# A macaron block on eight cores: the fixed orders of TensorE, ScalarE, VectorE and GpSimd laid anew

**Profiler page.** One profiled execution on the slowest core, in us unless ns is written; L12 is line 12 of the kernel. 1 busy time (PEld: TensorE's weight loads), 2 busy tenths in 40 slices (PEclk: granted clock), 3 DMA queues, 4 the chain that ended last, 5 costly groups with the idle time before them and its releaser, 6 DMA issues.

```text
span 235.9 us, 4046 instructions; the slowest of 8 cores (232.9 to 235.9 us)
## 1 busy us (share of the span) xinstructions
PE 217.3 (92%) x1480; PEld 190.1 (81%) x1480; DVE 165.0 (70%) x382; ACT 109.2 (46%) x220; POOL 76.5 (32%) x66
## 2 busy tenths in 40 slices
PE   7698599979999999999999999868999988999995
PEld 2577599879999989998889999645676766888884
DVE  2389677967877887867577767869994887435451
ACT  3465646645324157357384132362688932321321
POOL 8336729777500532222220522302030103053220
PEclk9769799999999999999999999999999999999999
DMA  6899995000000000000001000000000000000000
GB/s 135 268 325 304 321 321 178 1 0 3 0 0 3 0 1 3 0 3 0 0 3 44 3 3 1 0 0 3 0 0 0 4 0 0 3 0 0 0 26 22
DMA packets 5492, 11.67 MB, mean 49 GB/s; under 512 B 736, under 2 KB 2144, under 8 KB 5472
## 3 DMA queue, kind: packets, MB, share of 16 engines
q1 hardware_dynamic: 5040, 11.14, 15.5%
q10 hardware_dynamic: 432, 0.26, 0.4%
HBM read 11.14 MB, written 0.26 MB: 48 GB/s over the span
## 4 chain that ended last, share of the span: by engine, by line
PE 74%; DVE 15%; DVEq 3%; ACT 3%; issue 3%; DMA 1%; ACTq 0%
PE g_ps L441 5%; PE acc L512 4%; PE g_ps L443 4%; PE g_ps L442 4%; PE acc L513 4%; PE acc L514 4%; PE bank L422 3%; PE bank L609 3%; PE acc L632 3%; PE t_ps L422 2%; PE acc L633 2%; PE acc L459 2%; PE acc L461 2%; PE acc L460 2%; PE u_ps L441 2%
## 5 line engine op out<-in xcount | busy, mean ns | idle before, releaser
L1007 POOL TENSOR_TENSOR hid<-hid,R 128x512 f32<-128x512 f32 x12 | 16.0, 1334 | 70.7 <-DVE hid L813 56.3
L992 POOL TENSOR_TENSOR w_lo<-w_in,w_hi 128x768 fp32r<-128x768 f32 x17 | 31.8, 1887 | 16.3 <-ACT w_hi L648 16.3
L441 PE MATMUL g_ps<-xt_hi,w_hi 128*128 128x256 f32 (+1 forms) x98 | 29.4, 300 | 3.0 <-DVE hid L788 3.0
L442 PE MATMUL g_ps<-xt_lo,w_hi 128*128 128x256 f32 (+1 forms) x98 | 28.0, 286 | 0.0
L443 PE MATMUL g_ps<-xt_hi,w_lo 128*128 128x256 f32 (+1 forms) x98 | 28.0, 286 | 0.0
L512 PE MATMUL acc<-w_hi,h_hi 128*128 128x256 f32 x96 | 27.8, 289 | 0.0
L648 ACT ACTIVATE h_hi<-t_ps 128x512 fp32r<-128x512 f32 x24 | 14.4, 599 | 28.1 <-DVE t_ps L804 11.8
L513 PE MATMUL acc<-w_lo,h_hi 128*128 128x256 f32 x96 | 27.1, 283 | 0.0
L514 PE MATMUL acc<-w_hi,h_lo 128*128 128x256 f32 x96 | 27.0, 281 | 0.0
L999 POOL TENSOR_TENSOR hid<-hid,spread 128x512 f32<-128x512 f32 x12 | 16.3, 1363 | 32.7 <-DVE hid L788 32.7
L666 ACT ACTIVATE hid<-g_ps 128x512 f32<-128x512 f32 x24 | 14.4, 601 | 23.9 <-PE g_ps L443 23.8
(11 more groups left out here) (164 smaller groups left out, 621.7 us busy)
## 6 DMA issues: line engine op xcount, KB each, us to landing
w_in<-in_w SPq DMA_DIRECT2D x23, 384.0 KB, 14.5
X<-in_x SPq DMA_DIRECT2D x3, 128.0 KB, 9.3
w_in<-in_w SPq DMA_DIRECT2D x3, 128.0 KB, 4.6
qkv_in<-in_qkv SPq DMA_DIRECT2D x1, 384.0 KB, 15.4
proj_in<-in_proj SPq DMA_DIRECT2D x1, 256.0 KB, 15.2
mask<-in_mask SPq DMA_DIRECT2D x1, 256.0 KB, 2.6
out_y<-X SPq DMA_DIRECT2D x2, 128.0 KB, 1.7
X<-in_x ACTq DMA_DIRECT2D x1, 128.0 KB, 3.7
```

The source lines that it names most:

```text
L441: nc.tensor.matmul(dst, hi, xt_hi[:, c, cols], start=(c == 0), stop=False)
L442: nc.tensor.matmul(dst, hi, xt_lo[:, c, cols], start=False, stop=False)
L992: tt(w_lo[:, p, :], w_in[:, p, :], w_hi[:, p, :].bitcast(F32), ALU.subtract).then_inc(split_rest, 1)
```

**Old kernel.**

| what | before |
|---|---|
| median of 3 executions | 236.88 us (236.82 to 237.13) |
| profiled execution, its own time | 237.67 us |
| its span on the slowest core (the others from 232.9) | 235.9 us |
| TensorE busy | 217.3 us (92%) |
| VectorE busy | 165.0 us (70%) |
| ScalarE busy | 109.2 us (46%) |
| GpSimd busy | 76.5 us (32%) |
| granted TensorE clock, mean of a core | 0.977 to 0.985 |

**Task.**

```python
def _L0_ffn_ref(x):                       # 32 experts of 96, top 8, T x 256
    probs = softmax(x @ gate_w.T)
    top_vals, top_idx = top_k(probs, 8)
    routing = zeros.at[arange(T)[:, None], top_idx].set(top_vals / sum(top_vals))
    g, u = einsum("th,eih->eti", x, Wg), einsum("th,eih->eti", x, Wu)
    out = einsum("eti,ehi->eth", silu(g) * u, Wd)
    return einsum("te,eth->th", routing, out)

def _L0_attn_ref(x):                      # 16 heads of 16, 4 key heads
    q, k = rope(x @ Wq), rope(x @ Wk);  v = x @ Wv
    return (causal_softmax(q @ k.T / 4) @ v) @ Wproj

x = x + 0.5 * _L0_ffn_ref(layernorm(x))   # x is 4 x 512 x 256
x = x + _L0_attn_ref(layernorm(x))
x = x + 0.5 * _L0_ffn_ref(layernorm(x))
```

**Patch.** Only the four lists change. All steps stay, each once; most keep their neighbourhood and move by one to a few places. Both versions have 18 products of zeros (`warm` 0 to 17). Before, 11 stand ahead of the first `turn`, one between the first and the second, and six behind; after, 15 stand ahead of the first, none between the two, and three behind. The beginnings of the lists:

```diff
 PE_ORDER = [
     ("warm", 0), ... ("warm", 10),
-    ("turn", "1", 0), ("warm", 11), ("turn", "1", 1), ("part", 0), ("warm", 12), ("logits", 0), ("warm", 13), ("part", 1), ("warm", 14), ("warm", 15),
-    ("G", 0), ("part up",), ("U", 0), ("warm", 16), ("G", 1), ("warm", 17), ("spread", 0), ("U", 1), ("G", 2), ("U", 2), ("D", 0), ("G", 3), ("D", 1),
+    ("warm", 11), ("warm", 12), ("warm", 13), ("warm", 14), ("turn", "1", 0), ("turn", "1", 1), ("warm", 15), ("warm", 16), ("part", 0), ("warm", 17),
+    ("logits", 0), ("part", 1), ("part up",), ("G", 0), ("U", 0), ("spread", 0), ("G", 1), ("U", 1), ("G", 2), ("D", 0), ("U", 2), ("G", 3), ("U", 3),
 ACT_ORDER = [
-    ("first hi", 0), ("turn", "1", 0), ("turn", "1", 1), ("whole", "1", 0), ("whole", "1", 1), ("first hi", 1), ("split hi", 1), ("tops", 0),
-    ("split hi", 2), ("first hi", 2), ("split hi", 3), ("tanh", 0), ("split hi", 4), ("split hi", 5), ("tanh", 1), ("spread", 0), ("split hi", 6),
+    ("first hi", 0), ("first hi", 1), ("turn", "1", 0), ("whole", "1", 0), ("first hi", 2), ("turn", "1", 1), ("whole", "1", 1), ("split hi", 1),
+    ("split hi", 2), ("tops", 0), ("split hi", 3), ("tanh", 0), ("split hi", 4), ("split hi", 5), ("spread", 0), ("tanh", 1), ("hi it", 0),
 DVE_ORDER = [
-    ("stats", "1", 0), ("stats", "1", 1), ("norm", "1", 0), ("turn", "1", 0), ("norm", "1", 1), ("turn", "1", 1), ("tops", 0), ("split lo", 1),
-    ("route", 0), ("split lo", 2), ("gate it", 0), ("up it", 0), ("split lo", 4), ("gate it", 1), ("weigh it", 0), ("up it", 1), ("split lo", 6),
+    ("stats", "1", 0), ("stats", "1", 1), ("norm", "1", 0), ("norm", "1", 1), ("turn", "1", 0), ("turn", "1", 1), ("tops", 0), ("split lo", 1),
+    ("route", 0), ("split lo", 2), ("gate it", 0), ("up it", 0), ("split lo", 4), ("weigh it", 0), ("gate it", 1), ("up it", 1), ("lo it", 0),
 POOL_ORDER = [
-    ("stats", "1", 0), ("first lo", 0), ("stats", "1", 1), ("first lo", 1), ("pool lo", 3), ("pool lo", 5), ("first lo", 2), ("pool lo", 7),
+    ("stats", "1", 0), ("stats", "1", 1), ("first lo", 0), ("first lo", 1), ("pool lo", 3), ("pool lo", 5), ("first lo", 2), ("pool lo", 7),
...
```

More of the change, by code:

```diff
@@ L79 @@
     ("warm", 0), ("warm", 1), ("warm", 2), ("warm", 3), ("warm", 4), ("warm", 5), ("warm", 6), ("warm", 7), ("warm", 8), ("warm", 9), ("warm", 10),
-    ("turn", "1", 0), ("warm", 11), ("turn", "1", 1), ("part", 0), ("warm", 12), ("logits", 0), ("warm", 13), ("part", 1), ("warm", 14), ("warm", 15),
[11 rows of a table removed]
-    ("begin gate", 0), ("logit", "2", 1), ("D", 21), ("gate", 0), ("D", 22), ("D", 23), ("begin gate", 1), ("begin up", 0), ("gate", 1), ("up", 0),
[8 rows of a table removed]
-    ("st", 2, 3, 2), ("av", 2, 2, 3), ("av", 2, 3, 0), ("hidden", 3), ("st", 2, 3, 3), ("begin gate", 5), ("gate", 5), ("back", 2, 0),
@@ L102 @@
[L102 to L105, removed]
@@ L106 @@
-    ("begin up", 8), ("up", 8), ("begin gate", 10), ("down", 6), ("begin up", 9), ("up", 9), ("hidden", 8), ("gate", 10), ("begin up", 10),
-    ("begin down", 7), ("down", 7), ("hidden", 9), ("up", 10), ("begin down", 8), ("begin gate", 11), ("gate", 11), ("hidden", 10), ("down", 8),
-    ("begin up", 11), ("up", 11), ("begin down", 9), ("down", 9), ("hidden", 11), ("begin down", 10), ("down", 10), ("begin down", 11), ("down", 11),
+    ("warm", 11), ("warm", 12), ("warm", 13), ("warm", 14), ("turn", "1", 0), ("turn", "1", 1), ("warm", 15), ("warm", 16), ("part", 0), ("warm", 17),
[12 rows of a table added]
@@ new lines @@
+    ("begin gate", 1), ("gate", 1), ("up", 0), ("turn", "a", 2), ("turn", "a", 3), ("qkv", 2), ("begin up", 1), ("hidden", 0), ("up", 1), ("qkv", 3),
[9 rows of a table added]
+    ("proj", 2), ("begin up", 5), ("hidden", 4), ("begin down", 3), ("down", 3), ("turn", "2", 2), ("up", 5), ("begin gate", 6), ("logit", "2", 2),
+    ("gate", 6), ("begin down", 4), ("hidden", 5), ("begin up", 6), ("begin gate", 7), ("gate", 7), ("up", 6), ("down", 4), ("begin gate", 8),
+    ("gate", 8), ("begin up", 7), ("hidden", 6), ("up", 7), ("begin down", 5), ("down", 5), ("begin up", 8), ("begin gate", 9), ("hidden", 7),
@@ L109 @@
+    ("gate", 9), ("begin down", 6), ("up", 8), ("down", 6), ("begin down", 7), ("begin up", 9), ("up", 9), ("begin gate", 10), ("gate", 10),
+    ("hidden", 8), ("begin up", 10), ("up", 10), ("down", 7), ("begin gate", 11), ("hidden", 9), ("gate", 11), ("begin down", 8), ("down", 8),
+    ("hidden", 10), ("begin up", 11), ("up", 11), ("begin down", 9), ("down", 9), ("hidden", 11), ("begin down", 10), ("down", 10),
+    ("begin down", 11), ("down", 11),
 ]
 ACT_ORDER = [
-    ("first hi", 0), ("turn", "1", 0), ("turn", "1", 1), ("whole", "1", 0), ("whole", "1", 1), ("first hi", 1), ("split hi", 1), ("tops", 0),
@@ L113 @@
-    ("split hi", 2), ("first hi", 2), ("split hi", 3), ("tanh", 0), ("split hi", 4), ("split hi", 5), ("tanh", 1), ("spread", 0), ("split hi", 6),
[6 rows of a table removed]
-    ("ksplit", 0), ("hi it", 13), ("qkv", 1), ("tanh", 15), ("split hi", 25), ("kt", 0), ("qsplit", 1, 0), ("qsplit", 1, 1), ("ksplit", 1),
[4 rows of a table removed]
-    ("gate", 0), ("top", "2", 1), ("gate", 1), ("turn", "a", 2), ("turn", "a", 3), ("qkv", 2), ("hidden", 0), ("qsplit", 2, 0), ("ksplit", 2),
[3 rows of a table removed]
-    ("e", 2, 3, 1), ("e", 2, 3, 2), ("e", 2, 3, 3), ("hidden", 3), ("gather", 2, 1), ("turn", "y", 2), ("gate", 5), ("hidden", 4), ("turn", "2", 2),
@@ L130 @@
-    ("whole", "2", 2), ("gate", 6), ("top", "2", 2), ("hidden", 5), ("gate", 7), ("gate", 8), ("hidden", 6), ("gate", 9), ("hidden", 7),
-    ("hidden", 8), ("gate", 10), ("hidden", 9), ("gate", 11), ("hidden", 10), ("hidden", 11),
+    ("first hi", 0), ("first hi", 1), ("turn", "1", 0), ("whole", "1", 0), ("first hi", 2), ("turn", "1", 1), ("whole", "1", 1), ("split hi", 1),
+    ("split hi", 2), ("tops", 0), ("split hi", 3), ("tanh", 0), ("split hi", 4), ("split hi", 5), ("spread", 0), ("tanh", 1), ("hi it", 0),
[6 rows of a table added]
@@ new lines @@
+    ("qkv", 0), ("ksplit", 0), ("hi it", 13), ("qkv", 1), ("kt", 0), ("ksplit", 1), ("qsplit", 1, 0), ("tanh", 15), ("qsplit", 1, 1), ("hi it", 14),
[4 rows of a table added]
+    ("gate", 0), ("top", "2", 1), ("gate", 1), ("turn", "a", 2), ("turn", "a", 3), ("qkv", 2), ("ksplit", 2), ("hidden", 0), ("qkv", 3),
[4 rows of a table added]
+    ("turn", "2", 2), ("whole", "2", 2), ("gate", 6), ("top", "2", 2), ("hidden", 5), ("gate", 7), ("hidden", 6), ("gate", 8), ("hidden", 7),
+    ("gate", 9), ("hidden", 8), ("gate", 10), ("hidden", 9), ("gate", 11), ("hidden", 10), ("hidden", 11),
@@ L132 @@
 ]
 DVE_ORDER = [
-    ("stats", "1", 0), ("stats", "1", 1), ("norm", "1", 0), ("turn", "1", 0), ("norm", "1", 1), ("turn", "1", 1), ("tops", 0), ("split lo", 1),
[17 rows of a table removed]
-    ("stats", "a", 2), ("stats", "a", 3), ("norm", "a", 2), ("up", 0), ("norm", "a", 3), ("turn", "a", 2), ("turn", "a", 3), ("gated", 1), ("qkv", 2),
[9 rows of a table removed]
+    ("stats", "1", 0), ("stats", "1", 1), ("norm", "1", 0), ("norm", "1", 1), ("turn", "1", 0), ("turn", "1", 1), ("tops", 0), ("split lo", 1),
[17 rows of a table added]
+    ("stats", "a", 2), ("add", 1, 3), ("stats", "a", 3), ("norm", "a", 2), ("norm", "a", 3), ("turn", "a", 2), ("gated", 1), ("up", 0),
@@ L163 @@
+    ("turn", "a", 3), ("qkv", 2), ("ksplit", 2), ("qkv", 3), ("qsplit", 2, 0), ("ksplit", 3), ("h lo", 0), ("up", 1), ("qsplit", 2, 1), ("gated", 2),
[8 rows of a table added]
 ]
 POOL_ORDER = [
[4 rows of a table removed]
[4 rows of a table added]
     ("gate it", 18), ("gate it", 19), ("gate it", 20), ("stats", "2", 1), ("gate it", 21), ("gate it", 22), ("gate it", 23), ("weigh", 0),
```

**Outcome.** Faster: a run takes 0.94% less time than it did.

| what | before | after |
|---|---|---|
| median | 237.00 us (236.82 to 237.39, 4 executions) | 234.94 us (234.39 to 235.22, 4 executions) |
| ratio of the times, 95% interval | 1 | 0.9906 (0.989 to 0.9921) |
| profiled execution, its own time | 237.67 us | 235.0 us |
| its span on the slowest core | 235.9 us | 233.2 us |
| TensorE busy | 217.3 us (92%) | 216.9 us (93%) |

The change makes the kernel 0.94% faster, 2.1 us.

A forecast was written before the change was run, and what follows sets the result against it. TensorE, busy 92% of the span, was taken to bound the kernel. 236.9 us less 0.7 from the start and 0.3 from the long wait gave 235.9 us, range 233.9 to 238.2.

The forecast's parts named there:

- the start: Up to the second gate block: zeros fill TensorE's idle gap, router and gate come earlier, 0.7 us carried to the end.
- the long wait: TensorE's 2.5 us wait for the hidden block's low half: may shrink as VectorE's order changes, 0.3 us counted on average.
- The way to the other side: TensorE idles about 3 us before 18 us, clock falls on bound stretch, costing 2.5 us: 238.6 us; slower's chance 0.30.
- Attention and tail: Steps there are permuted by one or two places: zero counted, with an uncertainty of 1 us.

The follow-up runs named there:

- the new start alone: Kernel before with the beginnings of all four engine lists, zeros included, as in the change, every later step in its old order: 238.10 us, ratio 1.0005.
- the change with the old start: Changed kernel with the beginnings of all four engine lists, and so the zeros, put back as before; later steps in the new order: 235.50 us, ratio 0.9894.

**Why the prediction was right in direction and too small.**

**The direction.** Faster was forecast, 235.9 us for 236.9, and the kernel got faster, but twice as much: 234.94 us for 237.0. The forecast was made up of 0.7 us from the start, which was not to be had, and 0.3 us from the long wait, which was worth 2.4; that the direction came out right rests on the smaller term.

**The main cause.** VectorE's and GpSimd's splits of weights get in each other's way, and in the old order VectorE stood in such a stretched split, on all eight cores 2.24 or 2.25 us for 0.94, just ahead of the low half of the first hidden block, for which TensorE waited 2.49 us. The new order has the low half first. That swap alone, made in the kernel before, gave 234.69 us for 237.15 (ratio 0.9896, 0.9875 to 0.9916), as much as the whole change (0.9906). Undone alone in the changed kernel it cost half of the gain (0.9951), and undone together with the new place of two normalisations, which the old order had between the sixth and the seventh gate step, all of it (237.58 us for 237.16). By which waits the normalisations' place counts is not shown: the one trace with both undone, of a short execution of 236.1 us, has its two normalisations at 0.67 and 0.49 us, hardly stretched, and in the changed kernel itself seven of eight cores have one (2.03 to 2.05 us) and wait 1.33 to 1.36 us behind it. Moving one of these normalisations behind the seventh gate step, on top of the swap in the old order, took the kernel to 233.56 us: that is 1.4 us under the change, which had left this much.

**The step that failed: the size of the long wait.** The prediction counted 0.3 us for the wait of 2.5 us for the low half of the hidden block. The wait's removal measured 2.4 us (237.15 to 234.69 with the swap alone): on the slowest cores the wait went from 2.49 to 0.38 us, and the fall of the clock behind it, which five of eight cores had (0.72 from 24 to 28 us on the slowest), is on none. The row named the engine and the tensor for which TensorE waited; what stood in front of that tensor's step in VectorE's list, and that the diff moves just this, was left unread and put down as an average.

**The start, and what was carried from it.** The prediction said that the four products of zeros ahead of the first turn keep the clock up, that the router comes 0.7 us earlier, and that this reaches the end. The first two hold: the granted clock was 1.00 from 8 to 12 us for 0.66 and 0.50, the router products took 1.16 us in sum for 1.76, and the second gate block started 1.0 us earlier. The third does not, and it is the second step that failed: the new start alone gave 238.10 us (ratio 1.0005), and the change with the old start kept its gain (0.9894). In the kernel with the new start alone the second gate block began 0.84 us earlier on the slowest core (17.82 us for 18.66), but the clock then fell on TensorE's work (0.62 from 18 to 22 us), and the up block behind the wait for the low half began 0.4 us later than before (26.49 for 26.08), after a wait of 2.53 us. Over eight cores the time at 1.2 GHz fell from 8.1 to 2.6 us in mean, and TensorE's idle time from 12 to 72 us rose from 5.0 to 7.2 us: much of what the clock gave was waited away on VectorE.

**The way to the other side.** The forecast rival was that TensorE idles ahead of 18 us and the clock falls on work that counts, 2.5 us, which with 0.7 us gained was to give 238.6 us (the terms add up to 238.7). It happened, at half the size. In the changed kernel TensorE was busy for 0.75 us from 16 to 18 us, and the clock was 0.50, which is 1.2 GHz, from 18 to 20 us on the slowest core. Three of the eight cores kept 2.4 GHz throughout, and their first expert sum came at 71.89 to 72.63 us; on the five others at 73.62 to 75.03. In medians that is 1.2 us, less than the 2.4 us that the swap is worth. And the kernel before had fallen for longer: its cores ran 6.8 to 10.2 us at 1.2 GHz, those of the changed kernel none to 3.4 us, which is why the granted clock rose from 0.977 to 0.985 before to 0.991 to 1.000.

**Attention and tail.** Zero was forecast for everything behind the first pair, and it was zero: 158.2 us from that sum to the end in both kernels, and the new order confined to the part before it took 234.68 us.

**What to carry to other kernels.**

Where engines run fixed lists, read the longest wait of the bounding engine back by one step: which instruction stood ahead of the awaited one on its engine, and did it take its usual time? A stretched step there that can wait may be worth most of its length, and one swap may give what a new order of everything gives. Look at all cores: a step can be stretched on one and not on the next, and the slowest core sets the time. Work whose length depends on another engine's (splits in SBUF beside GpSimd) goes behind the step for which the bounding engine waits, not ahead of it.

**What the runs showed of the hardware.**

VectorE's split of 128x768 from SBUF took 0.94 to 0.96 us when it began 0.4 us or more ahead of GpSimd's and, in the two traces shown, 2.24 and 2.38 us when it began 0.39 and 0.25 us behind it. Wherever it began, from 0.2 us after the start of a GpSimd split of 1.82 to 1.85 us to its end, it ended 0.81 to 0.83 us after that one (102 such splits in the traces of all these kernels): at 25.42 us for 24.61 in the kernel before, at 25.63 for 24.82 with the swap. The later it begins, the less it is stretched (1.61 us there). A normalisation of 128x256 took 0.41 us free of GpSimd, and 2.09 and 1.84 us when GpSimd's splits ran beside it; it ended 0.14 us after GpSimd's (45.14 and 45.00 us). The low half of a hidden block, whose one input is in PSUM, took 0.69 us in the midst of a GpSimd split (at 23.41 us, GpSimd from 22.97 to 24.82). The profile counts the waiting inside an instruction as busy time: VectorE looks busy, not held.

The Trainium skill, page "SBUF — State Buffer", section "Who interferes with whom", says that VectorE with two inputs in SBUF contends with a GpSimd instruction that reads SBUF, and in a mode that uses both its ports with GpSimd as such, and: "Issue order, not op shape, decides who blocks." The traces agree: on two cores of one program the same split took 2.38 us behind GpSimd's start and 0.96 us ahead of it, and the step with one input in PSUM was not stretched. The recorded starts do not settle an order of 0.1 us: the normalisation of 2.09 us is recorded from 43.05 us, GpSimd's split beside it from 43.15.

The clock fell after a stretch in which TensorE still worked: busy for 1.47 of 4 us, then a granted clock of 0.62 over the next 4 us, in the kernel with the new start alone.
